# Reordering the half-row groups of a grouped convolution and tiling a mix by columns

### What does this kernel compute?

```python
# conv: kernel 9, padding 4, 4 groups of 32 channels; one bias per sample and channel from cond
x = x + conv_general_dilated(x, weight, padding=4, groups=4) + (cond @ c_weight.T)[:, :, None] + fside[None, :, None]
# mix: a 128x128 matrix per sample, blended from 8 experts by a softmax of a small router on cond
x = x + einsum("boi,bih->boh", agg_w, x) + agg_b[:, :, None]
# then a second conv and a second mix of the same form
```

### What was edited?

Each convolution is issued in another order. Before, each pair of output phases had its three half-row groups first and then its twelve full-row groups. After, the first pair has its full groups first and its half-row groups last, and the second pair has its half-row groups first and its full groups last, so that the six half-row groups of one convolution stand together. The waits for free banks stand in front of each phase's first matmul. The second mix, which took one matmul over all 128 output columns per pass, now takes four matmuls of 32 columns.

```diff
--- before.py
+++ after.py
@@ -604,28 +604,44 @@
                     pe.wait_ge(x_moved[b % 2], 16 * MOVES * (b // 2 + 1))
                 else:
                     pe.wait_ge(split[1], G * (b + 1))
-                for early, late in PAIRS:
-                    free(ORDER.index(early))
-                    free(ORDER.index(late))
+                def whole(q, reach, start, stop):
+
+                    for m in reach:
+                        for n, (w, x) in enumerate(PASSES):
+                            for g in range(G):
+                                last = nc.tensor.matmul(CONV[q][CG * g:CG * (g + 1), :],
+                                                        toep_half[l][:, w, g, m, CG * q:CG * (q + 1)], of[:, g, x, m:m + N],
+                                                        start=start and m == reach[0] and n == 0,
+                                                        stop=stop and m == reach[-1] and n == len(PASSES) - 1,
+                                                        tile_position=(0, CG * g))
+                    if stop:
+                        last.then_inc(product[2 * l], 1)
+
+                def halves(pair, start, stop):
 
                     for n, (w, x) in enumerate(PASSES):
                         for g in range(G):
-                            for q, m, row in ((early, 2, 0), (late, 0, HALF_ROWS)):
+                            for q, m, row in ((pair[0], 2, 0), (pair[1], 0, HALF_ROWS)):
                                 rows = slice(row, row + HALF_ROWS)
-                                nc.tensor.matmul(CONV[q][CG * g:CG * (g + 1), :],
-                                                 toep_half[l][rows, w, g, m, CG * q:CG * (q + 1)],
-                                                 of[rows, g, x, m:m + N], start=n == 0, stop=False,
-                                                 tile_position=(row, CG * g))
-                    for q, reach in ((early, (0, 1)), (late, (1, 2))):
-                        for m in reach:
-                            for w, x in PASSES:
-                                for g in range(G):
-                                    last = nc.tensor.matmul(CONV[q][CG * g:CG * (g + 1), :],
-                                                            toep_half[l][:, w, g, m, CG * q:CG * (q + 1)],
-                                                            of[:, g, x, m:m + N], start=False,
-                                                            stop=m == reach[1] and (w, x) == PASSES[-1],
-                                                            tile_position=(0, CG * g))
-                        last.then_inc(product[2 * l], 1)
+                                final = stop and n == len(PASSES) - 1
+                                last = nc.tensor.matmul(CONV[q][CG * g:CG * (g + 1), :],
+                                                        toep_half[l][rows, w, g, m, CG * q:CG * (q + 1)],
+                                                        of[rows, g, x, m:m + N], start=start and n == 0, stop=final,
+                                                        tile_position=(row, CG * g))
+                                if final and g == G - 1:
+                                    last.then_inc(product[2 * l], 1)
+
+                (a, c), (d, e) = PAIRS
+                free(0)
+                whole(a, (0, 1), True, False)
+                free(1)
+                whole(c, (1, 2), True, False)
+                halves((a, c), False, True)
+                free(2)
+                free(3)
+                halves((d, e), True, False)
+                whole(d, (0, 1), False, True)
+                whole(e, (1, 2), False, True)
 
             def conv0_free(b):
                 def free(place):
@@ -661,8 +677,10 @@
                     else:
                         pe.wait_ge(y_ready, PH * (b - 1) + place + 1)
                     for n, (w, x) in enumerate(PASSES):
-                        last = nc.tensor.matmul(MIX[place][:], mats[1][:, b, w, :], mix1_in[:, q, x, :], start=n == 0,
-                                                stop=n == len(PASSES) - 1)
+                        for g in range(G):
+                            cols = slice(CG * g, CG * (g + 1))
+                            last = nc.tensor.matmul(MIX[place][cols, :], mats[1][:, b, w, cols], mix1_in[:, q, x, :],
+                                                    start=n == 0, stop=n == len(PASSES) - 1, tile_position=(0, CG * g))
                     last.then_inc(product[3], 1)
 
             def sum_toep(l):
```

### Where does the old version spend its time?

The page is one execution under the profiler, slowest core; times in us unless marked ns, Lnnn a source line. Parts: engine busy times, 40 slices in busy tenths (PEclk is TensorE's granted clock), DMA queues, the critical chain, the costliest instruction groups (busy, mean ns, idle before and its releaser), DMA issues.

```text
span 715.2 us, 25539 instructions
## 1 busy us (share of the span) xinstructions
PE 657.1 (92%) x11524; PEld 287.7 (40%) x11524; DVE 526.0 (74%) x845; ACT 532.4 (74%) x673; POOL 18.1 (3%) x66
## 2 busy tenths in 40 slices
PE   3346669999999999999999999999999999999996
PEld 2116224444444444444444444444444444444442
DVE  5862786777778888777777777788887787786641
ACT  3433446888888888888888888888888887888666
POOL 0000000000000000000000000000000000000000
PEclk9999979999999999999999999999999999999998
DMA  8576450666655655555566666555556555444412
GB/s 336 175 103 102 96 135 10 179 178 179 176 143 143 175 139 162 167 173 159 172 177 178 179 179 172 139 153 159 145 170 173 165 167 166 120 119 121 120 61 118
DMA packets 48764, 108.77 MB, mean 152 GB/s; under 512 B 5520, under 2 KB 38544, under 8 KB 40464
## 3 DMA queue, kind: packets, MB, share of 16 engines
q1 hardware_dynamic: 48656, 107.14, 53.7%
HBM read 37.92 MB, written 33.55 MB: 100 GB/s over the span
## 4 chain that ended last, share of the span: by engine, by line
PE 89%; DVE 6%; ACT 2%; DMA 1%; issue 0%; SPq 0%; ACTq 0%; DVEq 0%
PE bank L623 49%; PE bank L615 14%; PE bank L664 12%; PE bank L651 11%; DVE x_half L405 1%; DVE mats L467 1%; PE bank L712 1%; DMA x_in<-in_x 1%; DVE x_max L389 1%; DMA conv_in<-x_half 1%; ACT y_out L316 0%; PE bank L689 0%; DVE mix_in L412 0%; PE bank L760 0%; SPq L237 0%
## 5 line engine op out<-in xcount | busy, mean ns | idle before, releaser
L623 PE MATMUL bank<-conv_in,toep_half 128*32 128x512 f16 x6144 | 361.2, 384 | 0.0
L412 DVE SCALAR_TENSOR_TENSOR mix_in<-bank,mix_in 128x512 f16<-128x512 f32 x256 | 176.4, 690 | 116.0 <-ACT mix_in L309 115.1
L309 ACT ACTIVATE mix_in<-bank 128x512 f16<-128x512 f32 x256 | 162.1, 633 | 131.5 <-PE bank L623 130.5
L623 PEld LDWEIGHTS bank<-conv_in,toep_half 128*32 128x32 f16 x6144 | 156.9, 97 | 196.0 <-issue 60.5
L296 ACT ACTIVATE x_half<-x_in,scale 128x512 f16<-128x512 f32 x128 | 178.6, 1403 | 3.4 <-DVE scale L400 2.7
L405 DVE SCALAR_TENSOR_TENSOR x_half<-x_in,scale,x_half 128x512 f16<-128x512 f32 x128 | 157.2, 1229 | 0.1
L316 ACT ACTIVATE y_out<-bank,bias,y_scale 128x512 f32<-128x512 f32 x128 | 151.7, 1374 | 4.7 <-PE bank L664 0.2
L615 PE MATMUL bank<-conv_in,toep_half 64*32 64x512 f16 x3072 | 109.5, 383 | 7.2 <-DMA conv_in<-x_half 3.9
L412 DVE SCALAR_TENSOR_TENSOR conv_in<-bank,conv_in 128x512 f16<-128x512 f32 x128 | 82.5, 687 | 30.4 <-ACT conv_in L309 30.4
L651 PE MATMUL bank<-mix_in,mats 128*32 128x512 f16 x1536 | 88.4, 379 | 1.8 <-DVE mix_in L412 1.8
L664 PE MATMUL bank<-mix_in,mats 128*128 128x512 f16 x384 | 88.5, 380 | 0.0
(11 more groups left out here) (122 smaller groups left out, 130.5 us busy)
## 6 DMA issues: line engine op xcount, KB each, us to landing
x_in<-in_x SPq DMA_DIRECT2D x32, 1024.0 KB, 8.7
conv_in<-x_half SPq DMA_DIRECT2D x256, 128.0 KB, 3.6
out<-y_out SPq DMA_DIRECT2D x32, 1024.0 KB, 5.6
toep<-in_toep SPq DMA_DIRECT2D x2, 768.0 KB, 8.6
experts<-in_experts SPq DMA_DIRECT2D x2, 512.0 KB, 10.9
expert_rows<-in_expert_rows SPq DMA_DIRECT2D x2, 512.0 KB, 11.4
y_out<-rows_high SPq DMA_DIRECT2D x16, 64.0 KB
y_out<-rows_low SPq DMA_DIRECT2D x16, 64.0 KB
```

The source lines that it names most:

```text
L309: nc.scalar.activation(dst, bank[:], ACT.Copy, scale=DOWN).then_inc(high[k], 1)
L412: nc.vector.scalar_tensor_tensor(half(LO), bank[:], DOWN, half(HI), ALU.mult, ALU.subtract).then_inc(split[k], 1)
L623: last = nc.tensor.matmul(CONV[q][CG * g:CG * (g + 1), :], toep_half[l][:, w, g, m, CG * q:CG * (q + 1)], of[:, g, x, m:m + N], start=Fals ...
```

### How fast was the old version?

| | |
|---|---|
| time, median of 3 (range) | 717.01 us (716.84 to 718.47) |
| the profiled execution: its time / its span | 717.08 us / 715.2 us |
| TensorE matmul, busy | 657.1 us (92%) |
| ScalarE, busy | 532.4 us (74%) |
| VectorE, busy | 526.0 us (74%) |
| TensorE's part of the chain that ended last | 89% |
| mean granted TensorE clock | 0.99 |

### What did the forecast say?

The prediction took TensorE's stream for the limit: five fewer changes of tile shape save 0.60 to 0.70 us a turn, 19 to 22 us over 32 turns, giving 697.5 us, between 692 and 708.

### What happened to the run time?

The kernel now needs 1.1% less time.

The kernel after takes 708.5 us (median of 4, 707.43 to 711.11) against 716.92 us before; the ratio is 0.9885, with a 95% interval of 0.9871 to 0.99. It is faster, as forecast, but by 8.4 us where 19.5 us were forecast, and the time is 0.5 us above the range.

The account below looks back on a forecast made before the run.

Parts of the forecast that it names:

- What bounds the kernel: Steady turns: TensorE, busy 90.00 of 90.00 us, is the limit; the change is worth what it takes out of its stream.
- The price of a change of tile shape: TensorE's turn: nine changes become four; five at 0.12 to 0.14 us save 0.60 to 0.70 us of 19.35 us.
- The mix at no cost: Second mix: four narrow matmuls in place of one should cost the same, as the other mix shows (2.69 against 2.70 us).
- The banks: Second convolution's half rows need the first one's last bank read before them; the margin shrinks from 3.6 to about 0.6 us.
- its rival: ScalarE and VectorE, pushed later, keep TensorE waiting for banks 1 us a turn; near 728 us; chance of slower 0.07.
- the first bank's read: In a convolution, the first quarter is complete about 1.2 us later, since its half rows come last.

### Why was the prediction too large?

**The main cause.** A turn is one pass of the loop, with two mixes and two convolutions on TensorE. The change took five of nine changes of tile shape out of each turn, and that made a turn without waits 18.67 us for 19.25. That alone is 17.4 us over the 30 turns that hold all four stages. The kernel became only 8.4 us faster because 7.1 us came back as a new wait, for the input of the first convolution, and 3.05 us at the start. (With the 0.6 us that two longer turns of the kernel before had, and 0.2 us at the end, these parts make up the 8.0 us between the two profiled executions.) With two of the input's four low halves, which VectorE writes and the DMA queue then moves, made a turn earlier, the wait vanished and the kernel took 700.46 us for 708.5; 7.2 us of that came in the turns. The same edit on the kernel before did nothing (717.38 us for 716.92).

**What bounds the kernel: right before the change, not after it.** The prediction took TensorE for the limit, as the profile of before showed. After the change its part of the chain that ended last is 55%, no longer 89%; with the two low halves made earlier it is 88% again.

**The price of a change of tile shape: right in kind, the size at the low end.** The prediction put it at 0.12 to 0.14 us, so 0.60 to 0.70 us a turn, and took this 32 times, from a turn of 19.35 us. The turn was 19.25 us (404.15 to 423.40), and 30 turns hold all four stages. Turns of 19.25, 19.14, 18.89 and 18.67 us with nine, eight, six and four changes (before; only the mix changed; only the order changed; both) give 0.11 to 0.12 us for each change fewer than nine, and 0.58 us in all. So 17.4 us stand where the forecast had 19.5: this part is about 2 of the 11 us by which the forecast missed. The Trainium skill's page "TensorEngine Tiling (Array Packing)", in Key Properties, says that a change of tiling mode, not just of tile, drains the engine. The traces agree: the weight loads pause for 0.42 us at such a change, and the turn loses 0.11 to 0.12 us by it; between the mixes and the full groups, which have one shape after the change, they do not pause in the turn read.

**The mix at no cost: right.** With the second mix alone put into column tiles, the mix took 2.70 us as before, the turn was 0.11 us shorter, for one change fewer, and the kernel took 714.02 us.

**The banks: right that none would be late, not in the size.** The prediction estimated that VectorE's last read of the first convolution's banks would be done 0.6 us before the second convolution's half rows need it. It was done at 416.42 us. The half rows begin at 416.98, but the first three groups of them write the banks of the first pair, which are read earlier; the last bank is needed by the other three, at about 417.6 (an estimate: half of their 1.42 us later). So the margin was about 1.2 us, and TensorE waited for no bank.

**The step that failed** was the check of what else the faster stream would run into: the prediction looked at banks alone, and its rival was a wait for banks. It left out the input of the next first convolution, and so put at nothing a wait that cost 7.1 us. VectorE makes that input's low halves between its reads of the first convolution's banks, and the DMA queue moves them when they are done. These are the last low half and the next first convolution in a turn of the kernel before, then in the kernel after (start, length, engine, line, operation):

```profile
416.31 1.21 DVE L405 SCALAR_TENSOR_TENSOR x_half<-x_in,scale,x_half 128x512 f16<-128x512 f32 x1
...
426.09 0.84 PE L615 MATMUL bank<-conv_in,toep_half 64*32 64x512 f16 x24
```

```profile
416.33 1.44 DVE L405 SCALAR_TENSOR_TENSOR x_half<-x_in,scale,x_half 128x512 f16<-128x512 f32 x1
...
423.61 2.78 PE L612 MATMUL bank<-conv_in,toep_half 128*32 128x512 f16 x48
```

From the end of the last low half to the convolution there were 8.57 us before (417.52 to 426.09) and 5.84 us after (417.77 to 423.61). Counted from the first mix of the turn (404.15 and 402.36), the low half ends 2.04 us later and the convolution starts 0.69 us sooner. Of the 2.04 us, 1.23 are the first bank's read, which starts later (6.29 us after the mix, then 7.52), as the prediction itself had said of that bank; the other 0.8 are the four low halves, which took 5.75 us together for 4.93. The transfer needs up to 6.93 us (511.82 to 518.75 in the turn with the longest wait): three issues of 0.6 us, then 4.97 to land, where the median is 3.5. So some turns waited and some did not. The transfers did not become slower: their median from issue to landing was 3.6 us before and 3.5 after, the longest 4.7 and 5.0. What the transfer lost was the time ahead of its deadline. The page of before had 3.6 us to landing and 256 issues, and the timeline the 8.57 us. The Trainium skill's page "Perfetto Trace Analysis", in Optimization Strategy, advises to look in the gaps of the limiting engine for what blocks it, and then to make that dependency start sooner or finish faster; the kernel with two low halves made earlier is that advice carried out, and it was worth 8.0 us.

**The start was not in the sum.** Turn 2, the first that holds all four stages, begins at 115.27, 115.18 and 114.84 us in the three kernels with the old order of the convolutions (before; the mix changed; the low halves earlier) and at 118.32, 116.88 and 117.60 us in the three with the new one (after; the mix put back; the low halves earlier). In the kernel after, turn 1 begins 0.43 us earlier and lasts 36.58 us for 33.10. TensorE waits 3.50 us in it for VectorE's reads while the second mix's matrices are made, and waited 1.82 us before the change. Another 1.5 us are in the two convolutions of turn 1: from the start of each, 18 groups take 6.64 and 6.52 us, for 5.91 and 5.74 before. There the clock is low. The stretch that ends with turn 1 (us; busy time and count of PE, PEld, DVE, ACT, POOL; granted clock, DMA share, GB/s), in the kernel before:

```profile
70.00:118.00 48.00, 36.59 (x676) 15.13 (x679) 33.52 (x49) 22.68 (x33) 2.13 (x6) 0.89 0.35 89
```

The same in the kernel after, with the turns behind it in the second row:

```profile
70.00:118.00 48.00, 33.70 (x614) 13.69 (x617) 31.59 (x47) 17.96 (x28) 1.66 (x5) 0.82 0.36 89
118.00:690.00 572.00, 567.55 (x11612) 269.98 (x11605) 469.30 (x684) 498.69 (x602) 15.85 (x55) 1.00 0.55 157
```

The mean clock is 0.82 of full speed in this stretch in all three kernels with the new order and 0.89 in all three with the old, and 1.00 behind it in all. In the kernel after it fell to its lower level, 1.2 of 2.4 GHz, while TensorE was idle (0.69 of full speed from 86 to 88 us, with no matmul, and 0.50 from 88 to 92), and two stretches of full groups (88.47 and 109.19 us) ran mostly at that level: 5.28 and 5.16 us long, where those of the steady turns are 2.8. With two low halves made earlier TensorE's wait for the matrices was 1.82 us again, but turn 1 was still 34.15 us long, and the clock still 0.82. Why the new order meets longer stretches at the low level there stays open.

### What carries over to other kernels?

Where TensorE is the limit, count the changes of tile shape in its order and put stretches of one shape together, also across stages; each change cost 0.11 to 0.12 us here. But before the saving is summed, list every input of the faster engine, transfers as well as buffers, and compare the time from its last producer to its use with the longest time to land, not the median. A reorder that brings a result later and its successor sooner takes from that margin twice.

### What did the runs show of the hardware that was not expected?

The same instructions of VectorE and ScalarE got longer with the new order. The low half (L405) took 1229 ns in the mean before and 1401 after, the write of the output (L316) 1374 and 1542:

```profile
L405 DVE SCALAR_TENSOR_TENSOR x_half<-x_in,scale,x_half 128x512 f16<-128x512 f32 x128 | 179.2, 1401 | 0.1
L316 ACT ACTIVATE y_out<-bank,bias,y_scale 128x512 f32<-128x512 f32 x128 | 167.5, 1542 | 1.7
```

In the kernel after with two low halves made earlier they took 1345 and 1513 ns; with the same edit on the kernel before, 1245 and 1367. So they follow what changed on TensorE more than VectorE's own order. Neither part of the change alone gives the whole rise: 1303 and 1426 ns with only the order of the convolutions changed, 1263 and 1382 with only the second mix in column tiles. Four low halves a turn at 172 ns more are 0.7 us, which made the input still later; what slows them was not isolated.
